# Attention on 8 cores: cosine products of the rotation taken from PSUM by segments, two subtractions of low parts moved to later key blocks on VectorE

**Profiler page.** The page is one execution under the profiler, slowest core; times in us unless marked ns, Lnnn a source line. Parts: engine busy times, 40 slices in busy tenths (PEclk is TensorE's granted clock), DMA queues, the critical chain, the costliest instruction groups (busy, mean ns, idle before and its releaser), DMA issues.

```text
span 387.8 us, 4505 instructions; the slowest of 8 cores (383.0 to 387.8 us)
## 1 busy us (share of the span) xinstructions
PE 344.1 (89%) x1655; PEld 187.7 (48%) x1655; DVE 276.5 (71%) x333; ACT 170.6 (44%) x228; POOL 164.9 (43%) x86
## 2 busy tenths in 40 slices
PE   0889988999989969969979997999898977799996
PEld 0768645434334414323423422333284565687796
DVE  3567585686896994996797798677848689755522
ACT  1345433436435435426344445367521634341642
POOL 1033150395691771590491394470101239943200
PEclk9999996999999999998998999999999999999999
DMA  6942011150321412112101012600192132000001
GB/s 178 261 141 84 27 54 54 40 152 29 95 96 56 152 38 57 55 26 57 55 2 51 11 50 47 199 1 27 38 163 74 40 125 80 3 2 0 0 2 54
DMA packets 17345, 25.91 MB, mean 67 GB/s; under 512 B 4638, under 2 KB 10910, under 8 KB 16940
## 3 DMA queue, kind: packets, MB, share of 16 engines
q1 hardware_dynamic: 17324, 25.64, 22.2%
HBM read 16.40 MB, written 0.58 MB: 44 GB/s over the span
## 4 chain that ended last, share of the span: by engine, by line
PE 63%; DVE 21%; DMA 5%; issue 4%; POOL 3%; ACT 2%; SPq 0%; DVEq 0%; ACTq 0%; POOLq 0%
PE banks L483 12%; PE banks L469 10%; PE banks L438 10%; DVE maxima L1001 5%; PE banks L422 5%; PE banks L453 5%; DVE turned L901 4%; PE banks L467 4%; PE banks L527 3%; DVE wqk_lo L901 3%; PE banks L686 3%; PE banks L696 3%; DMA wo_raw<-in_ca_wo 3%; PE banks L584 2%; DVE o_lo L901 2%
## 5 line engine op out<-in xcount | busy, mean ns | idle before, releaser
L1001 DVE TENSOR_REDUCE maxima<-banks 128x2 f32<-128x1024 f32 x64 | 77.9, 1220 | 46.1 <-PE banks L453 46.1
L1197 POOL TENSOR_TENSOR sums<-sums,probs 128x1024 f32<-128x1024 f32 x35 | 91.0, 2599 | 44.4 <-DVE sums L901 33.7
L779 ACT ACTIVATE probs<-banks 128x1024 f32<-128x1024 f32 x64 | 65.5, 1023 | 68.0 <-PE banks L469 66.6
L483 PE MATMUL banks<-probs,values 128*64 128x512 f32 x256 | 71.7, 640 | 0.2
L469 PE MATMUL banks<-turned 64*128 64x512 f32 x256 | 66.6, 598 | 0.0
L1197 POOL TENSOR_TENSOR z_swap<-z_swap,sin 128x512 f32<-128x512 f32 (+1 forms) x16 | 31.2, 1947 | 66.5 <-DMA z_swap<-z 66.5
L453 PE MATMUL banks<-k_hi,q_hi 64*128 64x512 f32 x128 | 35.3, 553 | 12.1 <-DVE maxima L1001 12.1
L453 PEld LDWEIGHTS banks<-k_hi,q_hi 64*128 64x128 f32 x128 | 11.8, 183 | 50.3 <-DVE maxima L1001 42.9
L483 PEld LDWEIGHTS banks<-probs,values 128*64 128x64 f32 x256 | 12.9, 138 | 45.2 <-issue 37.0
L901 DVE TENSOR_TENSOR turned<-z_swap,z 128x512 f32<-128x512 f32 (+1 forms) x16 | 29.2, 1824 | 0.0
L467 PE MATMUL banks<-neg_max,row_of_ones 64*128 64x512 f32 x128 | 27.9, 431 | 1.2 <-DVE neg_max L901 1.2
(11 more groups left out here) (140 smaller groups left out, 618.5 us busy)
## 6 DMA issues: line engine op xcount, KB each, us to landing
z_swap<-z SPq DMA_DIRECT2D x16, 256.0 KB, 2.3
wqk_raw<-in_w_qk SPq DMA_DIRECT2D x8, 256.0 KB, 2.7
z_swap<-z SPq DMA_DIRECT2D x16, 128.0 KB, 2.4
w_raw<-in_ff_w SPq DMA_DIRECT2D x2, 1024.0 KB, 10.6
cross_z_swap<-cross_z SPq DMA_DIRECT2D x16, 128.0 KB, 2.1
divisor<-inv_d SPq DMA_DIRECT2D x14, 128.0 KB, 3.3
gate_weights<-in_gate_w SPq DMA_DIRECT2D x4, 256.0 KB, 7.1
wv_raw<-in_w_v SPq DMA_DIRECT2D x2, 512.0 KB, 9.7
```

The costliest lines, as they stand in the source:

```text
L483: mm = nc.tensor.matmul(bank(O_BANK)[HEADS[h]], m.v[:, kt, dims], m.probs[(p * KT + kt) % PROBS][:, h], start=(kt == 0), stop=(kt == KT - 1))
L779: nc.scalar.activation(m.probs[n % PROBS][:].rearrange("p h n -> p (h n)"), banks[:, 2 * (kt % 2):2 * (kt % 2) + 2].rearrange("p h n -> p ...
L1001: nc.vector.tensor_reduce(m.maxima[:, :, qt, half:half + 1], banks[:, scan_banks(p, n):scan_banks(p, n) + 2], AX.X, ALU.max) \
L1197: tensor = lambda out_, a, b, op: nc.gpsimd.tensor_tensor(out_, a, b, op)
```

**Old kernel.**

- time, median of 3 runs: 388.24 us (387.88 to 400.03)
- profiled execution: its time: 389.59 us
- its span, slowest core: 387.8 us (cores: 383.0 to 387.8)
- TensorE (PE) busy: 344.1 us, 89%
- VectorE (DVE) busy: 276.5 us, 71%
- ScalarE (ACT) busy: 170.6 us, 44%
- GpSimd (POOL) busy: 164.9 us, 43%
- chain that ended last: PE 63%, DVE 21%, DMA 5%
- `top`, a reduction of 128x1024 from PSUM (L1001): 1220 ns, x64
- mean granted TensorE clock, 143 to 174 us: 0.94 of full speed

**Reference program.**

```python
# x (4, 1024, 256), 16 heads of 64; _adaln: layer norm, then a scale and a shift from cond
def _attn(xq, ctx, wq, wkv, wo, bo):
    q = _heads(xq @ wq)
    k, v = jnp.split(ctx @ wkv, 2, axis=-1)
    k = _heads(k); v = _heads(v)
    q = _rope(q, sq, cq)          # (xe*cos - xo*sin, xe*sin + xo*cos)
    k = _rope(k, sk, ck)
    sim = jnp.einsum('bhnd,bhmd->bhnm', q, k) * DH ** (-0.5)
    a = jax.nn.softmax(sim, axis=-1)
    o = jnp.einsum('bhnm,bhmd->bhnd', a, v)
    ...
    return o @ wo + bo
x = _attn(attn_in, attn_in, sa_wq, sa_wkv, sa_wo, sa_bo) + x      # the change acts here
x = _attn(cross_in, ctx_n, ca_wq, ca_wkv, ca_wo, ca_bo) + x       # 64 context rows
x = gelu(ffn_in @ ff_w1 + ff_b1) @ ff_w2 + ff_b2 + x
```

**Change tried.** The cosine product is no longer made in place on `z` after the swap has been loaded. For pairs 1 to 7 it is made in three parts, one for each segment, in steps 0, 1 and 2, reading the projection from the PSUM bank WORK after ScalarE's copy of it and writing a new tile `z_cosine`; the next use of WORK by TensorE waits for this product instead of the copy. Pair 0 keeps two products, from `z` into the new tile. ScalarE's copy to `z` waits for the loads of the previous pair's swap, no longer for its `rope`. `low_outputs` goes from step 4 to step 5. `low_qk` goes from step 4 to step 7 (from round 0 on), ahead of `negated` and behind `rope` of the keys. On the queue of SyncE the load of the next projection weights, which waits for `low_qk`, goes behind the transfers of the row sums.

```diff
@@ -116,6 +116,7 @@
         self.wv_lo = [at("wv_lo0", 157, [KD, HALF], F32R), at("wv_lo1", 191, [KD, HALF], F32R)]
 
         self.z, self.z_sw = at("z", 39, [3, HALF]), at("z_swap", 45, [3, HALF])
+        self.z_cos = at("z_cosine", 57, [3, HALF])
         self.q_hi, self.k_hi = at("q_hi", 51, [HALF], F32R), at("k_hi", 53, [N], F32R)
         self.wqk_raw = at("wqk_raw", 63, [KD, 2, P])
         self.wqk_hi, self.wqk_lo = at("wqk_hi", 65, [KD, 2, P], F32R), at("wqk_lo", 67, [KD, 2, P], F32R)
@@ -201,7 +202,7 @@
         self.wqk_in, self.wqk_hi, self.wqk_lo = dma("wqk_in"), c("wqk_hi"), c("wqk_lo")
         self.proj, self.z_read = c("proj", 3), c("z_read", 3)
         self.swap_q, self.swap_k = dma("swap_q", 2), dma("swap_k", 2)
-        self.sine, self.cosine, self.rope = c("sine", 2), c("cosine", 2), c("rope", 2)
+        self.sine, self.cosine, self.rope = c("sine", 2), c("cosine", 3), c("rope", 2)
         self.hi = c("hi", 2)
         self.scan, self.scan_read = c("scan", 2 * QT), c("scan_read", 2 * QT)
         self.top, self.top_turned, self.neg = c("top"), c("top_turned"), c("neg")
@@ -277,6 +278,8 @@
     cp_buf = lambda t: m.cp[t % P_BUFS]
     diagonal = lambda tile, h: tile[HEADS[h], :, h * DH:(h + 1) * DH]
     ctx_v_ps = lambda h: (bank(6)[HEADS[h]], bank(7)[HEADS[h]])
+
+    work_read = lambda p, n: (s.cosine if p else s.z_read).at(p, n)
 
     with nc.Block() as block:
 
@@ -338,8 +341,6 @@
                 if real(t - 1):
                     sp.wait_ge(*s.sum_read.at(t - 1))
                     sp.dma_start(sums_d, m.divisor[0:P:DH]).then_inc(s.sum_out.sem, 16)
-                if real(t + 4):
-                    qk_weights(t + 4)
                 if real(t - 1):
 
                     sp.wait_ge(*s.sum_out.at(t - 1))
@@ -349,6 +350,8 @@
                     sp.wait_ge(*s.inv_out.at(t - 1))
                     for h in range(2):
                         sp.dma_start(m.divisor[HEADS[h]], inv_d[h].partition_broadcast(DH)).then_inc(s.inv_in.sem, 16)
+                if real(t + 4):
+                    qk_weights(t + 4)
                 if t == HP - 3:
                     sp.wait_ge(*s.proj.at(HP - 1))
                     sp.dma_start(m.wo_raw[:], io["sa_wo"].rearrange("(h p) d -> p h d", p=P)).then_inc(s.wo.loaded.sem, 16)
@@ -499,19 +502,19 @@
 
                 if step == 0 and real(t + 2):
                     if t > -2:
-                        pe.wait_ge(*s.z_read.at(t + 1))
+                        pe.wait_ge(*work_read(t + 1, 3))
                     if s.sum_read.due(t - 2):
                         pe.wait_ge(*s.sum_read.at(t - 2))
                     projection(t + 2, 0)
                 if step == 1 and real(t + 2):
-                    pe.wait_ge(*s.z_read.at(t + 2, 1))
+                    pe.wait_ge(*work_read(t + 2, 1))
                     projection(t + 2, 1)
                 if step == 2 and real(t + 2):
-                    pe.wait_ge(*s.z_read.at(t + 2, 2))
+                    pe.wait_ge(*work_read(t + 2, 2))
                     projection(t + 2, 2)
                 if step == 3 and real(t - 1):
                     if real(t + 2):
-                        pe.wait_ge(*s.z_read.at(t + 2))
+                        pe.wait_ge(*work_read(t + 2, 3))
                     if s.sum_read.due(t - 2):
                         pe.wait_ge(*s.sum_read.at(t - 2))
                     sum_rows(t - 1)
@@ -757,8 +760,11 @@
 
             def read_z(p, seg):
                 act.wait_ge(*s.proj.at(p, seg + 1))
-                if s.rope.due(p - 1):
-                    act.wait_ge(*s.rope.at(p - 1))
+                if s.swap_q.due(p - 1) and seg == 0:
+                    act.wait_ge(*s.swap_q.at(p - 1))
+                    act.wait_ge(*s.swap_k.at(p - 1))
+                    if p == 1:
+                        act.wait_ge(*s.rope.at(0))
                 copy(m.z[:, seg], bank(WORK)).then_inc(s.z_read.sem, 1)
 
             def high_parts(p):
@@ -983,17 +989,23 @@
             table = lambda t, keys: t[:, 0:N if keys else HALF].rearrange("p (a n) -> p a n", n=HALF)
 
             def cosine(p, keys):
-                if p == 0 and not keys:
+                if not keys:
                     dve.wait_ge(*s.tables_in.at(0))
-                dve.wait_ge(*(s.swap_k if keys else s.swap_q).at(p))
-                tensor(z_part(m.z, keys), z_part(m.z, keys), table(m.cos, keys), ALU.mult).then_inc(s.cosine.sem, 1)
+                dve.wait_ge(*s.z_read.at(p, 3 if keys else 1))
+                tensor(z_part(m.z_cos, keys), z_part(m.z, keys), table(m.cos, keys), ALU.mult).then_inc(s.cosine.sem, 1 + keys)
+
+            def cosine_of_segment(p, seg):
+                dve.wait_ge(*s.z_read.at(p, seg + 1))
+                if seg == 0:
+                    dve.wait_ge(*s.rope.at(p - 1))
+                tensor(m.z_cos[:, seg], bank(WORK), m.cos[:, seg_cols[seg]], ALU.mult).then_inc(s.cosine.sem, 1)
 
             def rope(p, keys):
-                dve.wait_ge(*s.cosine.at(p, keys + 1))
+                dve.wait_ge(*s.cosine.at(p, 3 if keys else 1))
                 dve.wait_ge(*s.sine.at(p, keys + 1))
                 if s.score.due(p - 3):
                     dve.wait_ge(*s.score.at(p - 3))
-                tensor(z_part(m.turned[p % 3], keys), z_part(m.z_sw, keys), z_part(m.z, keys), ALU.add).then_inc(s.rope.sem, 1)
+                tensor(z_part(m.turned[p % 3], keys), z_part(m.z_sw, keys), z_part(m.z_cos, keys), ALU.add).then_inc(s.rope.sem, 1)
 
             def top(p, n):
                 qt, half = n // 2, n % 2
@@ -1070,22 +1082,22 @@
                         top(t + 1, n)
                     if step == 1 and real(t - 2):
                         divide(t - 2)
-                    if step == 2 and real(t + 2):
-                        cosine(t + 2, 0)
+                    if step < 3 and t >= -1 and real(t + 2):
+                        cosine_of_segment(t + 2, step)
+                    if step == 2 and t == -2:
+                        cosine(0, 0)
                     if step == 3 and real(t + 2):
                         rope(t + 2, 0)
-                    if step == 4 and real(t - 2):
+                    if step == 5 and real(t - 2):
                         low_outputs(t - 2)
-                    if step == 4 and real(t + 3):
+                    if step == (KT - 1 if t >= 0 else 4) and real(t + 3):
                         low_qk(t + 3)
-                    if step == 5 and real(t + 2) and t != -1:
-                        cosine(t + 2, 1)
+                    if step == 5 and t == -2:
+                        cosine(0, 1)
                     if t == -2 and step == 6:
                         low_v(1)
                     if step == top_step(t) - 1 and real(t + 1):
                         combine(t + 1)
-                    if step == 5 and t == -1:
-                        cosine(1, 1)
                     if step == 6 and real(t - 1):
                         reciprocals(t - 1)
                     if step == 6 and real(t + 2) and t != -1:
```

**Effect.** The kernel now needs 3.0% more time.

The kernel after takes 401.1 us (median of 4 runs, 398.12 to 406.86) beside 388.6 us: the ratio is 1.030, with a 95% interval of 1.0225 to 1.0378. The forecast was 380.5 us. The medians are of all executions; the ratios leave out those in a slower state, in which one die takes over 1% longer than the other at a lower clock, or the run over 1.5% longer than the kernel's fastest.

What follows compares the result with a forecast made beforehand. TensorE was taken as busiest but stopped by VectorE, whose readings the scans wait for. Gains of 6.75 us in rounds 0 to 4 and about 1 us in round 5, together 7.75, gave 380.5 us, 8 in 10 between 373.5 and 388.

Steps and rivals of the forecast that it cites:

- TensorE's wait would mostly be moved, from the last scan to the projection: At each round's end: the last scan's 2.93 us wait for VectorE's reading mostly becomes a wait of the next projection.
- as forecast (0.7): Round's end on VectorE: low_qk, the weights' subtraction, takes 0.7 us with GpSimd idle, directly ahead of the next projection.
- A round gains about 1.35 us: One steady round: the next projection starts at 176.0 instead of 177.3, a gain of about 1.35 us.
- the clock as a possible gain only: TensorE's slow stretches (granted clock 0.94 of full): if shorter stops spare them, up to 7 us better.
- The rest of the sum: One round's end: the sixth scan's reading ends at 168.0, low_outputs at 171.7, keys' rope at 175.2; projection starts at 176.0.
- Five rounds have a low_qk: 6.75 us: Rounds 0 to 4, each with a low_qk, gain 6.75 us together.
- Round 5 has none, about 1 us gained: Round 5, without a low_qk: TensorE's wait goes outright, about 1 us.
- The way to slower that I named: Steps 1 and 2: PSUM products wait for GpSimd, WORK comes free late; 1.6 us a round more, 396 us; slower 0.07.

**Why the prediction was wrong.**

The main cause: the subtraction that makes the low part of the projection weights was put behind the rotation of the keys, directly ahead of the projection that needs it. On core 0 TensorE waits for it 13.0 us in five rounds (2.4 to 3.1 us each), and behind each of these stops it works at a lower clock (0.50 to 0.63 of full over 4 us), which costs some 8 us more. Before, only three rounds had a stop of this kind (2.9 us each, at the last scan). With this one subtraction back in key block 4 and the rest of the change kept, the kernel took 376.1 us, 3.5% less than before; with it alone moved late in the old kernel, and the load of the next weights with it, 404.2 us, 3.8% more.

- **That TensorE's wait would mostly be moved, from the last scan to the projection: right for rounds 2 to 4.** There a wait of 2.9 us at the last scan gave way to one of 2.4 to 2.6 us at the projection; in all, the waits of core 0's scans fell from 11.6 to 2.4 us. The weights' subtraction took 0.68 us with GpSimd idle, as forecast (0.7), at the ends of rounds 1 to 4; at the end of round 0 it met one of GpSimd's additions and took 2.84 us. The low part of the outputs waited out one of GpSimd's additions (2.40 us).
- **"A round gains about 1.35 us": wrong, and the step that failed is the work behind the wait.** From the projection's start to the end of the sixth scan's reading I took 21.7 us, as in the kernel before, and counted the clock as a possible gain only. Measured on core 0: 22.6, 22.7, 22.6, 24.1 and 22.8 us in rounds 1 to 5. The stop now stands directly ahead of a projection. Behind the one of round 4 the clock was 0.50 of full for 4 us, the 1.2 GHz level, and in round 3 the projection's matmuls showed 0.63 us instead of 0.39. The rest of the sum held: 8.3 us from that reading to the next projection in round 3, 8.0 forecast. Rounds 2 to 4, which had such a stop before as well, took 31.2, 30.9 and 32.4 us instead of 30.9, 30.8 and 30.8: no gain. With matmuls of no use put into the wait the clock stayed up, the same stretch took 21.2 to 21.3 us, rounds 29.4 to 29.8 us and the kernel 387.8 us. The projection started only 0.75 us sooner in the five rounds together, and they were 9.0 us shorter: some 8 us were the clock's. Rounds 2 to 4 were then 1.3 us shorter than before, the gain that was forecast.
- **"Five rounds have a low_qk: 6.75 us": wrong in the base it was taken from.** I took one round's length, 31.0 us, for all, and read the stop at the last scan as one of each round; it stood in rounds 2 to 4 only. A low part of the outputs is made two rounds after its scores, so round 1 has none; its one subtraction stopped TensorE little, and it took 27.6 us. The new wait hit it with full force: 31.2 us, and 29.8 even with the wait filled and the clock up.
- **"Round 5 has none, about 1 us gained": wrong in the round that pays.** The subtraction at the end of round 4 is what round 5's projection waits for. Round 5 took 27.7 us before and 31.1 after. Rounds 1 and 5 together lost 7.0 us of the 9.0 us by which rounds 1 to 5 grew on core 0. With the wait filled and the clock up they lost 3.9 us together, as much as rounds 2 to 4 gained: on this core's rounds the change would have brought nothing even without the clock's share.
- **The way to slower that I named was another one, and it fell.** The products from PSUM don't wait for GpSimd: one of them took 0.69 us in the midst of an addition, as these rows of core 0 after show (timeline).

```profile
196.90 2.37 POOL L1209 TENSOR_TENSOR sums<-sums,probs 128x1024 f32<-128x1024 f32 x1 [7.41 <-DVE sums L907]
...
198.01 0.69 DVE L907 TENSOR_TENSOR z_cosine<-banks,cos 128x512 f32<-128x512 f32 x1
```

With these products alone changed, the two subtractions left where they were, the kernel's ratio to before was 0.990. The Trainium skill's page "SBUF — State Buffer", section "Who interferes with whom", says that a VectorE instruction with two inputs in SBUF contends with a GpSimd instruction that reads SBUF, and one with at most one such input doesn't; the trace agrees, with 0.69 us here and 2.40 us for the low part of the outputs, both inputs of which lie in SBUF.

The two good parts of the change, then, were hidden by the third. Taking the cosine from PSUM and parting the two subtractions by a reading cuts the scans' waits (11.6 to 3.7 us on core 0 with the weights' subtraction back in its block; 11.6 still with the cosine alone changed), and without long stops the clock stayed at full speed (1.00 from 84 to 220 us): rounds of 26.7 to 28.1 us.

What stays open is why the clock was held at 0.81 on cores 4 to 7 in the profiled execution after. These cores set its time, and their loss is of another kind: TensorE waited 3.8 us for the subtraction in four rounds, beside 9.9 on core 0, but its work was slower, and rounds 2 to 5 took 31.7 to 31.8 us on core 6. The slowest of them took 396.0 us, the slowest of the others 394.3, so by this difference the hold added some 1.7 us there. In the other three executions of this kernel two to six cores had a mean clock of 0.90 to 0.92, so a part of the 12.5 us between the medians is this hold's and not the wait's. A kernel that waits less, that with the subtraction put back, had a mean clock of 0.991 and more on every core in its profiled execution, so the missing waits don't suffice for it.

**What to carry to other kernels.**

Before an operation is moved "later, where there is room", look up its reader: the room ends where the reader starts, and here the next reader was the busiest engine's, at the start of the next round of the pipeline. Price a stop of TensorE with the work behind it at the lower clock, taken from rows behind such a stop (here some 1.7 us a round on top of 2.4 to 3.1 us of wait), and price each round by its own rows, as the first and last rounds of a pipeline lack some of the operations. Two operations that each wait for another engine's turn seem to cost less apart, with the reading that others wait for between them, than side by side (rounds of 136.4 and 146.8 us in all here, with the place of one load also changed).

**What the runs showed of the hardware that was not expected.**

- Each of five stops of 2.4 to 3.1 us ahead of the projection was followed by a lower clock, 0.50 to 0.63 over 4 us. Of four stops of 1.3 to 1.45 us, with the subtraction one place earlier, three were not (1.00 of the clock, rounds of 28.5 us) and one was (0.65 from 200 to 204 us, a round of 30.0 us). The Trainium skill's page "TensorE: Matmul & The Clock Gate", section "Part 1: The HAM clock gate", describes a gate that passes half of the pulses until activity releases it; the trace agrees, with 0.50 behind the stop of round 4 and 1.00 where nine spare matmuls filled it.
- Extra matmuls made the kernel faster: 45 of them, 2.3 us for nine, brought 401.1 us back to 387.8.
- Cores 4 to 7 of the kernel after were granted 0.81 of the clock, neither of the two levels, from 98 to 258 us (mean over the whole span 0.918 to 0.919). The Trainium skill's page "TensorE: Matmul & The Clock Gate", section "Seeing it yourself", names a peak-current limiter that takes a whole die to 13/16, or 81.2%. The figure agrees with these cores' 0.81. That the whole die is taken doesn't hold for another execution of this kernel: there cores 0 and 1 had a mean clock of 0.914, and cores 2 and 3 of the same die 0.972 and 0.970.
